# Mixer units run one behind the other, first norm from the variance, and the shared expert as 3.5 and 2 units

## What was changed

- The first norm of a block (layernorm, then rmsnorm) comes from mean and variance alone: the row's length is sqrt(512 v) over sqrt(v + 1e-5). The pass of squares over the first norm goes; block 0 is scaled on VectorE, the others on ScalarE, which also takes the row scaling of the second norm.
- All four blocks of x are loaded straight into `acc` at the start, in their order among the first weights, block 0 in two halves; before, one buffer took them in turn. Centering is done in place, later. Constants are loaded behind the first weights and used later.
- A mixer unit is cut in two steps. U does its convolution, which then frees the PSUM slot; V, behind the next unit's U, does silu, product and the two roundings. D comes three units behind U in the mixer, not two.
- Pieces of expert weights are split in units from 8 on (24 in the mixer) instead of from 5 on (27).
- The shared expert (704 hidden) was 6 units of 128 with zeros as filling, 3 before the slots and 3 in the tail. Now it is 3 whole and one half unit of 64 before the slots, and 2 in the tail. A half unit has gate and up rows in one tile: U is 12 matmuls, D per tile of 128 tokens is one matmul of 128 rows (high and low hidden rows stacked), one of 64 rows, and one for the bias, which was there before.
- A first "T" waits for half of its transposed rows instead of all. In the tail, sums are added after each unit instead of each second one.

```diff
-SHARED_UNITS = (3, 3)
+SHARED_UNITS = (4, 2)
+HALF = P // 2
...
-FIRST_PIECE, MIX_PIECES = 5, 27
+FIRST_PIECE, MIX_PIECES = 8, 24
...
-    before[0] += [("T", 0, 0, 0), ("T", 0, 0, 1), ("split", 1), ("stats", 1)]
-    after[0] += [("split", 2), ("center", 1)]
-    after[1] += [("squares", 0, 1), ("scale", 0, 1), ("split", 3)]
-    before[3].append(("T", 0, 1, 0))
-    after[2].append(("stats", 2))
-    after[3] += [("T", 0, 1, 1), ("center", 2), ("squares", 0, 2)]
-    after[4].append(("scale", 0, 2))
-    after[5].append(("stats", 3))
-    after[6].append(("center", 3))
-    after[7].append(("squares", 0, 3))
-    after[8].append(("scale", 0, 3))
+    after[0] += [("stats", 1), ("split", 2)]
+    after[1] += [("norm", 1), ("split", 3), ("consts", 1)]
+    after[2].append(("center", 0))
     for b in range(2, NB):
+        after[at[MIX, 0, b, 0] - 5].append(("stats", b))
+        after[at[MIX, 0, b, 0] - 4].append(("norm", b))
+    for b in range(1, NB):
+        after[at[MIX, 0, b, 0] + 1].append(("center", b))
         u = at[MIX, 0, b, 0]
         before[u - 2].append(("T", 0, b, 0))
         before[u - 1].append(("T", 0, b, 1))
...
-        after[last + 2].append(("squares", 1, b))
-        after[last + 2].append(("scale", 1, b))
+        after[last + 3].append(("squares", 1, b))
+        after[last + 3].append(("scale", 1, b))
...
-    steps = [("stats", 0), ("center", 0), ("squares", 0, 0), ("scale", 0, 0), ("split", 0)]
+    mixed = at[MLP, 0, 0, 0]
+    due = {n: [] for n in range(ahead + 2)}
+    for u in range(ahead - 2):
+        due[u + (3 if u <= mixed else 2)] += down(u)
+
+    steps = [("stats", 0), ("norm", 0), ("split", 0), ("T", 0, 0, 0), ("T", 0, 0, 1), ("consts", 0), ("split", 1)]
     for n in range(ahead):
-        steps += (down(n - 2) if n >= 2 else []) + before[n] + [("U", n, inside.get(n))] + after[n]
+        if n == mixed:
+            steps.append(("V", n - 1, None))
+        steps += due[n] + before[n] + [("U", n, inside.get(n) if n >= mixed else None)]
+        if 0 < n < mixed:
+            steps.append(("V", n - 1, inside.get(n)))
+        steps += after[n]
...
-        if n >= ahead + 4 and n % 2 == 0:
-            tail.append(("S", (n - ahead - 4) // 2))
+        if n >= ahead + 4:
+            tail.append(("S", n - ahead - 4))
...
+            def load_first(b):
+
+                src = x[b * TB:(b + 1) * TB, :].rearrange("(t p) d -> p t d", p=P)
+                if b:
+                    sp.dma_start(acc[:, b], src).then_inc(x_here[b], 16)
+                else:
+                    sp.dma_start(acc[:, b, 0:2], src[:, 0:2]).then_inc(x_half, 16)
+                    sp.dma_start(acc[:, b, 2:4], src[:, 2:4]).then_inc(x_here[b], 16)
...
+            def up_half(slot, w_of, rows_t):
+
+                for k in range(KD):
+                    for n, (pw, px) in enumerate(PASSES):
+                        mm = pe.matmul(ring[:, 2 * slot, :], w_of(pw, k * P, P), rows_t(px, k),
+                                       start=(k == 0 and n == 0), stop=(k == KD - 1 and n == 2))
+                mm.then_inc(filled, 2)
+
+            def down_half(hslot, w_of, b):
+
+                for t in range(NT):
+                    rows_h = hidden[:, hslot, 0, 0, t * P:(t + 1) * P]
+                    pe.matmul(downs[:, t, :], rows_h, w_of(0, HALF_UP, D), start=False, stop=False)
+                    pe.matmul(downs[:, t, :], rows_h[0:HALF], w_of(1, HALF_UP, D)[0:HALF], start=False, stop=False)
+                    pe.matmul(downs[:, t, :], cwt(b)[:, t * P:(t + 1) * P], ob16[:], start=False, stop=True
+                              ).then_inc(tile_done, 1)
...
+                    elif kind == "norm" and step[1]:
+                        b = step[1]
+                        nat_free(0, b)
+                        scales_here()
+                        centered(acc[:, b], nat, norms[:, b, 2, :], norms[:, b, 3, :]).then_inc(nat_ready, 1)
+                    elif kind == "scale":
+                        b = step[2]
+                        scales_here()
+                        for t in range(NT):
+                            ins = act.activation(nat[:, t, :], acc[:, b, t, :], ACT.Copy, scale=small[:, 5, t:t + 1])
+                        ins.then_inc(nat_ready, 1)
...
+                    elif kind == "V":
+                        u = step[1]
+                        act.wait_ge(freed, item_of[("U", u)] + 1)
+                        act.activation(tmp[:, u % 2, :], tmp[:, u % 2, :], ACT.Silu).then_inc(conv_silu, 1)
+                        if step[2] is not None:
+                            split_high(step[2])
+                        act.wait_ge(h_made, u + 1)
+                        if u >= HSLOTS:
+                            act.wait_ge(tile_done, tiles(u - HSLOTS + 1))
+                        act.activation(hidden[:, u % HSLOTS, 0, 0, :], h32[:], ACT.Copy).then_inc(h_high, 1)
...
+            def norm(b):
+
+                root()
+                link(dve.reciprocal(norms[:, b, 0, :], small[:, 2, :]))
+                dve.scalar_tensor_tensor(out=norms[:, b, 1, :], in0=mv[:, :, 0], scalar=-1.0, in1=norms[:, b, 0, :],
+                                         op0=ALU.mult, op1=ALU.mult)
+                link(dve.tensor_tensor(small[:, 4, :], small[:, 3, :], norms[:, b, 0, :], ALU.mult))
+                link(dve.tensor_scalar(small[:, 4, :], small[:, 4, :], 1e-12, float(D) ** -0.5, ALU.max, ALU.mult))
+                link(dve.reciprocal(small[:, 5, :], small[:, 4, :]))
+                link(dve.tensor_tensor(norms[:, b, 2, :], norms[:, b, 0, :], small[:, 5, :], ALU.mult))
+                ins = dve.scalar_tensor_tensor(out=norms[:, b, 3, :], in0=mv[:, :, 0], scalar=-1.0,
+                                               in1=norms[:, b, 2, :], op0=ALU.mult, op1=ALU.mult)
+                if b:
+                    ins.then_inc(center_ready, 1)
+                    return
+                link(ins)
+                for t in range(NT):
+                    ins = dve.tensor_scalar(nat[:, t, :], acc[:, b, t, :], norms[:, b, 2, t:t + 1],
+                                            norms[:, b, 3, t:t + 1], ALU.mult, ALU.add)
+                ins.then_inc(nat_ready, 1)
...
-                ins.then_inc(conv_ready, 1)
+                    if tap == TAPS - 3:
+                        dve.wait_ge(z_ready, u + 1)
+                ins.then_inc(freed, 1)
+
+            def mixer_hidden(u, piece_at):
+
+                dve.wait_ge(conv_silu, u + 1)
+                if u:
+                    dve.wait_ge(h_ready, gated(u))
+                dve.tensor_tensor(h32[:], tmp[:, u % 2, :], sil[:, u % 2, :], ALU.mult).then_inc(h_made, 1)
                 if piece_at is not None:
                     split_low(piece_at)
-                dve.wait_ge(conv_silu, u + 1)
-                dve.tensor_tensor(h32[:], tmp[:, u % 2, :], sil[:, u % 2, :], ALU.mult).then_inc(freed, 1)
                 dve.wait_ge(h_high, u + 1)
```

More of the change, by code:

```diff
@@ L36 @@
 COLS = {MIX: UP + D, MLP: UP + 2 * D, SHARED: UP + D}
+HALF_UP = KD * P
+HALF_COLS = HALF_UP + D
 WCOLS = 4 * COLS[MLP]
@@ L113, in plan @@
             after[16 * group + 3 * j + 3].append(("split", 4 * (group + 1) + j))
-    for j, u in enumerate((51, 54, 57)):
+    for j, u in enumerate((51, 54, 57, 60)):
         after[u].append(("split", 16 + j))
@@ L146, in layer @@
     item_of = {s: n for n, s in enumerate(items)}
-    LEAD = 2
     N_ITEMS = len(items)
     item_of.update({s: N_ITEMS + n for n, s in enumerate(s[:2] for s in tail if s[0] == "U")})
-    splits = [s[-1] for s in steps if s[0] in ("split", "U") and s[-1] is not None]
+    splits = [s[-1] for s in steps if s[0] in ("split", "U", "V") and s[-1] is not None]
     seq_of = {w: i for i, w in enumerate(splits)}
@@ L270, in layer @@
         sums_loaded = [sem(f"sums_loaded{i}") for i in range(2)]
+        x_half = sem("x_half")
+        x_here = [sem(f"x_here{b}") for b in range(NB)]
         x_loaded = sem("x_loaded")
@@ L327, in layer @@
         cw_ready = sem("cw_ready")
-        conv_ready = sem("conv_ready")
+        h_made = sem("h_made")
+        z_ready = sem("z_ready")
         places_ready = sem("places_ready")
@@ L376, in unit_weights, with halved @@
             if (ph, g) == (SHARED, 1):
[L377 to L380, removed]
+                return lambda pw, a, n: flat[:, c0 + 2 * pw * COLS[SHARED] + a:c0 + 2 * pw * COLS[SHARED] + a + n]
             buf = 0 if ph == SHARED else g
             return lambda pw, a, n: weights[:, buf, pw, c0 + a:c0 + a + n]
+        def halved(u):
+            return units[u][:2] == (SHARED, 0) and units[u][4]
         def expert(j, a, n, pw):
@@ L479, in load_shared @@
                 n = COLS[SHARED]
[L480 to L486, removed]
+                for pw in range(2):
+                    sp.dma_start(flat[:, 2 * pw * n:2 * (pw + 1) * n].rearrange("p (c n) -> p c n", c=2),
+                                 s_split[:, :, pw, :].rearrange("c p n -> p c n")).then_inc(shared_loaded, 16)
```

(155 more changed lines are left out.)

76 lines of the change are left out of this document (27 added, 49 removed).

## What the kernel has to compute

```python
x = L0_attn_x                                  # (4, 512, 512): 2048 tokens of 512
x = x + attn(layernorm(x))                     # layernorm: (x - m) / sqrt(v + 1e-5)
x = x + ffn(layernorm(x))

def attn(x):                                   # rmsnorm: h / max(|h|, 1e-12) * 512**0.5
    h = rmsnorm(x)
    xp, z = split(h @ W_in.T)                  # 1024 channels each
    xc = causal_conv(xp, conv_w, conv_b)       # depthwise, 4 taps along the tokens
    x = x + (silu(xc) * silu(z)) @ W_out.T
    h = rmsnorm(x)
    return x + relu(h @ W_mlp1.T) @ W_mlp2.T   # 2048 hidden

def ffn(x):
    probs = softmax(x @ gate_w.T)              # 16 experts, the 6 best of probs + gate_b
    y = sum over the 6 of prob_e * ((silu(x @ w1_e.T + b1_e) * (x @ w3_e.T + b3_e)) @ w2_e.T + b2_e)   # 352 hidden
    z = (silu(x @ ws1.T + bs1) * (x @ ws3.T + bs3)) @ ws2.T + bs2       # shared expert, 704 hidden
    return y + z
```

## The kernel as it stood

| stretch, us | TensorE busy | VectorE busy | ScalarE busy | granted clock |
|---|---|---|---|---|
| 0 to 20 | 0.00 | 11.54 | 6.25 | 1.00 |
| 20 to 40 | 16.82 | 14.28 | 9.29 | 0.91 |
| 40 to 60 | 11.85 | 13.25 | 12.34 | 0.87 |
| 60 to 80 | 17.60 | 12.62 | 13.14 | 0.87 |
| 80 to 100 | 16.28 | 16.75 | 10.36 | 0.83 |
| 100 to 140 | 31.63 | 29.28 | 25.34 | 0.92 |
| 140 to 220 | 79.48 | 57.94 | 44.82 | 1.00 |
| 220 to 300 | 72.14 | 64.09 | 47.10 | 0.96 |
| 300 to 680 | 374.24 | 212.30 | 135.70 | 1.00 |
| 680 to 720 | 36.65 | 26.69 | 14.52 | 1.00 |
| 720 to 760 | 31.94 | 29.21 | 6.29 | 0.93 |
| 760 to 1540 | 762.47 | 317.65 | 247.92 | 0.99 to 1.00 |
| 1540 to 1617 | 73.10 | 31.80 | 11.85 | 1.00 |

### Profiler output for the unedited kernel

How to read it: one execution, slowest core, us unless ns; L and a number is a source line. 1 busy time by engine, 2 the same in 40 slices (tenths; PEclk the granted TensorE clock), 3 DMA queues, 4 the chain that set the end, 5 groups by cost and what they waited for, 6 DMA issues and landing times.

```text
span 1616.6 us, 26880 instructions
## 1 busy us (share of the span) xinstructions
PE 1524.2 (94%) x8420; PEld 831.4 (51%) x8421; DVE 837.4 (52%) x1579; ACT 584.9 (36%) x879; POOL 411.7 (25%) x446
## 2 busy tenths in 40 slices
PE   4788998999999999998999999899799999999999
PEld 2333443444444444443466666566466666666544
DVE  6677777884443457566344444343344344444344
ACT  3665555643322343331133333233233333333211
POOL 0000000000000005546234444444344444444200
PEclk9899999999999999999999999999999999999999
DMA  4234444447754544101555646777844744444423
GB/s 141 83 118 148 167 168 146 151 166 286 250 205 135 184 168 152 61 28 36 188 134 88 146 84 146 202 206 199 264 84 80 207 87 80 85 83 84 60 76 125
DMA packets 85333, 222.38 MB, mean 138 GB/s; under 512 B 11940, under 2 KB 13476, under 8 KB 84248
## 3 DMA queue, kind: packets, MB, share of 16 engines
q1 hardware_dynamic: 57176, 162.73, 29.3%
q0 software_dynamic: 28096, 58.84, 20.1%
HBM read 140.95 MB, written 80.58 MB: 137 GB/s over the span
## 4 chain that ended last, share of the span: by engine, by line
PE 70%; DVE 14%; DMA 8%; ACT 5%; issue 2%; POOLq 1%; POOL 0%; SPq 0%; ACTq 0%; DVEq 0%
PE ring L731 21%; PE ring L641 19%; PE downs L652 14%; PE downs L750 11%; DMA sums_at<-rows,pair_now 7%; PE ring L720 2%; DVE tmp L1090 2%; PE ring L740 2%; DVE moe L1045 2%; DVE weights L1045 1%; DVE acc L1363 1%; DVE rows L1071 1%; DVE h L1099 1%; PE ring L670 1%; ACT weights L877 1%
## 5 line engine op out<-in xcount | busy, mean ns | idle before, releaser
L641 PE MATMUL ring<-xt,weights 128*128 128x512 f16 x2048 | 472.3, 383 | 20.2 <-DVE h L1099 12.8
L731 PE MATMUL ring<-weights,moe 128*128 x2664 | 417.1, 313 | 1.9 <-POOLq L596 1.1
L652 PE MATMUL downs<-weights,hidden 128*128 128x512 f16 x1408 | 333.6, 386 | 27.3 <-DVE acc L1363 18.5
L641 PEld LDWEIGHTS ring<-xt,weights 128*128 128x128 f16 x2048 | 200.4, 99 | 263.3 <-DVE h L1099 14.7
L731 PEld LDWEIGHTS ring<-weights,moe 128*128 128x128 f16 x2664 | 260.4, 98 | 132.2 <-issue 4.4
L565 POOL DMA_INDIRECT place_at<-pair_i,table_i x96 | 95.5, 995 | 673.8 <-DVE table_i L1202 645.8
L750 PE MATMUL downs<-weights,moe 128*128 x999 | 235.1, 381 | 14.7 <-DVE moe L1288 14.7
L652 PEld LDWEIGHTS downs<-weights,hidden 128*128 128x128 f16 x1408 | 138.5, 99 | 201.4 <-issue 30.8
L606 POOL DMA_INDIRECT sums_at<-rows,pair_now x111 | 177.3, 1597 | 147.4 <-ACT rows L914 103.8
L1288 DVE TENSOR_TENSOR moe<-ring,moe 128x384 f16<-128x384 f32 x111 | 61.9, 558 | 245.8 <-ACT moe L907 245.8
L750 PEld LDWEIGHTS downs<-weights,moe 128*128 128x128 f16 x999 | 97.9, 98 | 109.4 <-issue 17.1
(11 more groups left out here) (172 smaller groups left out, 1176.3 us busy)
## 6 DMA issues: line engine op xcount, KB each, us to landing
staged<-w_moe SPq DMA_DIRECT2D x64, 544.0 KB, 4.7
e_split<-moe SPq DMA_DIRECT2D x64, 544.0 KB, 3.4
weights<-e_split SPq DMA_DIRECT2D x16, 1408.0 KB, 7.4
weights<-e_split SPq DMA_DIRECT2D x16, 768.0 KB, 6.7
rows<-x SPq DMA_DIRECT2D x8, 1024.0 KB, 5.9
staged<-w_mlp SPq DMA_DIRECT2D x8, 1024.0 KB, 9.5
staged<-w_mix SPq DMA_DIRECT2D x8, 768.0 KB, 6.1
staged<-b_moe SPq DMA_DIRECT2D x16, 352.0 KB, 8.7
```

Source lines behind the costliest of these rows:

```text
L641: mm = pe.matmul(ring[:, 2 * slot + m, :], w_of(pw, w0, P), rows_t(px, k), start=(k == 0 and n == 0), stop=(k == KD - 1 and n == 2))
L652: mm = pe.matmul(downs[:, t, :], hidden[:, hslot, ph, c, t * P:(t + 1) * P], w_of(pw, UP + c * D, D), start=(first and c == 0 and n == 0), ...
L731: mm = pe.matmul(ring[:, m, 0:HE], xs[:, i % 2, px, k * P:(k + 1) * P], expert(j, (2 * k + m) * HE, HE, pw), start=(k == 0 and n == 0), st ...
```

## Forecast, written ahead of the run

TensorE was taken to set the pace nearly everywhere. Matmuls 14, start 6, mixer stops 19, clock 7 and slots 5 sum to 51 us off 1616.8: 1566 us, between 1550 and 1584.

## Timing with the edit

Run time went down by 1.4%.

The changed kernel takes 1594.4 us (1589.38 to 1596.95) beside 1617.4: ratio 0.9855, 95% interval 0.9829 to 0.9881. It is 23 us faster where 51 us were forecast, and outside the range. The profiled execution took 1596.95 us, with a span of 1595.3 us.

A forecast was written before the change was run, and what follows sets the result against it.

The forecast's parts named there:

- squares and row scaling leave VectorE: Mixer: with this and units' chains running beside the next unit, 19 of 30 us of TensorE stops would go.
- The clock: From 20 to 140 us: the clock shortfall is worth about 10 us; fewer stops would gain 7.
- 64 matmuls fewer: Shared expert: 16 fewer matmuls per block, at 0.216 us each, would save 13.8 us, nearly sure.
- The start: Start of the mixer: first transpose at about 15 us instead of 20.8, a gain of 6 us.
- 5 us at the table of slots: Between 720 and 760 us: half units would fill TensorE's idle time of about 8 us, gaining 5.
- The rival, loads of all of x making the start slower: First blocks: delayed mixer weights and VectorE as the limit would give about 1630 us; chance of slower 0.02.

## Review

### Why the prediction was wrong

- **The main cause of the missing 28 us** is that the row scaling of the second norm moved from VectorE to ScalarE. With that scaling alone put back on VectorE the kernel took 1579.9 us and not 1594.4, so the move cost 14.5 us. The half unit's matmuls of 64 rows cost 4.4 more: with all 128 rows used as well, the kernel took 1575.5 us, inside the range that was forecast. The cause of the last 9 us stays open. The 23 us that were gained come from three things: with the skew (the mixer units run one behind the other) alone undone the kernel took 1606.9 us, so the skew is worth 12.5; with the shared expert's change alone on the old kernel the time fell by 8.9; and the new norms, loads and their order had no run of their own, but in the trace without the skew the 24th unit starts 15.4 us earlier than in the kernel before. These are measured from different kernels and need not add up.

- **The step that failed: "squares and row scaling leave VectorE", counted as a gain, so that 19 of 30 us of stops would go.** VectorE was the engine waited for in the old trace, and the forecast took relief of it as relief of the path. But the mixer's path goes through ScalarE first: it copies a unit out of PSUM, then VectorE does the taps, which free the slot. ScalarE walks its list in order, and the scaling stood 2.56 us, plus a wait for VectorE's reciprocal, ahead of that copy, three times (the fourth block's scaling falls into the MLP, without such a copy behind it). At the first of them a weight split stood between, too. There ScalarE starts the copy at 231.61 us although the unit's matmuls had ended at 227.9, and TensorE stops for 4.96 us. Without the first wait TensorE's stops up to 330 us fell from 36 to 31 us only; with the scaling back on VectorE they are 23.6. What the squares alone gave was not tried. That ScalarE was less busy than VectorE (36% and 52% of the span before) said nothing on this: what counts is what stands in the queue ahead of the one operation that is waited for.

- **The clock, forecast as 7 us of gain, gave nothing.** Its mean over the whole span was 0.985 before and 0.982 after. It rose where stops went (0.83 to 0.93 from 80 to 100 us) and fell where the new ones came (0.97 to 0.93 from 225 to 330 us; 1.00 with the scaling back on VectorE). The 24 matmuls of a unit take 7.01 us behind a stop of 4.96 us and 5.34 at full speed. So the stops that the scaling made cost nearly twice their length: some 7.8 us of stops, 13.7 us of time in that stretch. The Trainium skill says of this, in "TensorE: Matmul & The Clock Gate", "What's actually happening", that a monitor passes half or all of the clock's pulses by how busy the engine has been; the granted clock of 0.50 and then 1.00 within the slow unit agrees.

- **64 matmuls fewer, forecast as 13.8 us, gave 8.9 where the shared expert was changed alone.** The tail did shrink by 30.1 us, but the work ahead of the slots grew by 20.6 us and not by 17.3. A matmul of 64 rows between others of 128 and 96 came 0.31 us behind the one ahead, and the next 0.32 us behind it, instead of 0.216: 0.2 us more for each of the 16 tiles. With all 128 rows used the spacing was 0.22 us, and the kernel took 1575.5 us where it had taken 1579.9. The Trainium skill, "TensorEngine Tiling (Array Packing)", "Key Properties", says that changing the tiling mode drains TensorE, and under "Available Configurations" it lists 64 rows as a mode of its own. The longer spacing on the way to 64 rows and back would fit that, and the rows price it at 0.2 us; that it is a drain, no run here shows.

- **The start, forecast as 6 us, came and was lost again.** The first transpose came at 11.8 us instead of 20.8 and the first unit at 16.1 instead of 26.8. But a stop of 11.3 us follows, and the third unit starts at 42.2 us where it had started at 41.4; the lead over the kernel before grows only behind it, to 21.2 us at the 24th unit. The stop looked like an order of the list, with nothing in the next units that needed block 1. Moving those transposes by one unit doesn't remove it: the kernel took 1593.8 us, and TensorE stopped 6.51 us ahead of the fourth unit instead. Whether the late constants or the place of block 1's norm in the lists of ScalarE and VectorE sets its end stays open.

- **5 us at the table of slots did not come.** The stop at the table is 5.1 us (for a half unit's hidden rows) where it was 8.1 us, but the granted clock between 720 and 760 us fell from 0.93 to 0.87, and at 635 us there is a stop of 3.1 us that neither the kernel before nor the one with the shared expert's change alone has; the chain of waits follows it back to the load of a shared weight. The units that were to fill the hole need VectorE for their own elementwise work, and this stands behind the table in its list: the half unit's product starts at 740.4 us, right behind the last operation of the table, though its 12 matmuls had ended at 729.7.

- **The rival, loads of all of x making the start slower, did not show:** TensorE's transposes of block 1 wait for ScalarE's norm, not for a transfer, and VectorE takes up that block's statistics at 25.4 us straight behind other work.

### What to carry to other kernels

Before work moves from a busy engine to an idler one, look at what it will stand in front of in that engine's queue: here 2.6 us ahead of a copy out of PSUM cost more than 1.7 us on the busier engine, and the clock nearly doubled the price of the stops. When a unit is halved, look at the row counts of its matmuls and not only at their number; here a matmul of 128 rows with an extra term was cheaper than one of 64. A stop that a list seems to cause is tested by moving the step: here it moved along.

### What the runs showed of the hardware

A matmul of 64 rows between one of 128 and one of 96 exposed its own weight load and that of the next matmul (0.09 and 0.10 us, each starting with its matmul), and the two started 0.31 and 0.32 us behind the one ahead. 96 rows behind 128 cost nothing more: in the kernel before, three matmuls of 128 rows and the bias one of 96 took 0.87 us together, 0.217 us each.
